# Rounded passes for the mixing and dense products of two batches

## The edit

The values' weights of four heads lie in 512 columns of `v_hi` and `v_lo`. When the last value projection of the second half that reads them is done, the place is free. There GpSimd now writes high and low parts of: the mixing map of batch 0 and of batch 1, the transposed rows that are mixed, the dense weights, and the transposed rows that go into the dense product: seven splits of 128x512. TensorE then computes mixing and dense product of batches 0 and 1 in three rounded passes. GpSimd centres the dense weights in unit 17 and no longer in unit 19. Batches 2 and 3 keep the plain products.

```diff
+        def split_left(n):
+            return [w[:, :, n * PIECE:n * PIECE + DM] for w in (v_hi, v_lo)]
+
+        def split_right(n):
+            return [w[:, :, n * PIECE + DM:(n + 1) * PIECE] for w in (v_hi, v_lo)]
+
+        MIX_AT = {0: 0, 2: 1}
+        DENSE_WEIGHTS, DENSE_ROWS = 2, {0: 2, 2: 0}
...
+            def split_mix(part):
+                i, n = part
+                pe.wait_ge(mix_split, i // 2 + 1)
+                pe.wait_ge(x1_split, i // 2 + 1)
+                columns, rows_T = split_left(MIX_AT[i]), split_right(MIX_AT[i])
+                for m in range(n):
+                    for k in range(KT):
+                        mm = three_passes(bank_b[i][:, m * DM:(m + 1) * DM],
+                                          [x[:, k, m * P:(m + 1) * P] for x in rows_T], [w[:, k, :] for w in columns],
+                                          k == 0, k == KT - 1)
+                mm.then_inc(xm_ready, n)
+
             def cross_mix(part):
                 i, n = part
-                pe.wait_ge(x1_summed, 4 if i < 4 else 4 + 2 * (i // 2 - 1))
+                if i in MIX_AT:
+                    return split_mix(part)
+                pe.wait_ge(x1_summed, 4 + 2 * (i // 2 - 1))
...
             def dense(part, m):
                 i = part[0]
-                if part == B0:
-                    pe.wait_ge(weight_centred, KT + 1)
+                if part in (B0, B1):
+                    pe.wait_ge(dense_split, 1)
+                    pe.wait_ge(x2_split, i // 2 + 1)
+                    weights, rows_T = split_left(DENSE_WEIGHTS), split_right(DENSE_ROWS[i])
+                    for k in range(KT):
+                        three_passes(bank_b[i][:, m * DM:(m + 1) * DM], [x[:, k, m * P:(m + 1) * P] for x in rows_T],
+                                     [w[:, k, :] for w in weights], k == 0, False)
+                    return
...
+            def split_part(places, src):
+
+                nonlocal highs
+                high, low = places
+                pool.tensor_copy(high, src).then_inc(parts_high, 1)
+                highs += 1
+                pool.wait_ge(parts_high, highs)
+                return pool.tensor_tensor(low, src, high.bitcast(F32), ALU.subtract)
+
+            def split_mixing(part):
+
+                i = part[0]
+                place = MIX_AT[i]
+                pool.wait_ge(v_ready, HALF + 4 * place + 4)
+                pool.wait_ge(mix_centred, BATCH)
+                split_part(split_left(place), mix_T[:, i // 2, :, :]).then_inc(mix_split, 1)
+
+            def split_x1(part):
+                pool.wait_ge(x1_summed, 4)
+                split_part(split_right(MIX_AT[part[0]]), x1_T(part)).then_inc(x1_split, 1)
+
+            def split_dense():
+                pool.wait_ge(v_ready, HALF + 4 * DENSE_WEIGHTS + 4)
+                pool.wait_ge(weight_centred, KT + 1)
+                split_part(split_left(DENSE_WEIGHTS), ffn_w[:, :, 0:DM]).then_inc(dense_split, 1)
+
+            def split_x2(part):
+                pool.wait_ge(x2T_copied, end(part))
+                if part == B1:
+                    pool.wait_ge(xm_ready, end(B0))
+                split_part(split_right(DENSE_ROWS[part[0]]), x2_T(part)).then_inc(x2_split, 1)
...
                 if p == 13:
                     add_own()
+                if p == 17:
+                    centre_weights()
+                if p == 18:
+                    split_mixing(B0)
                 if p == 19:
-                    centre_weights()
+                    split_x1(B0)
+                if p == 22:
+                    split_mixing(B1)
+                if p == 23:
+                    split_x1(B1)
+                if p == 26:
+                    split_dense()
+                if p == 27:
+                    split_x2(B0)
+                if p == 28:
+                    split_x2(B1)
```

More of the change, by code:

```diff
@@ L211, in build @@
             sem(n) for n in ("xm_ready", "x2_summed", "x2T_ready", "x2T_copied"))
+        parts_high, mix_split, x1_split, dense_split, x2_split = (
+            sem(n) for n in ("parts_high", "mix_split", "x1_split", "dense_split", "x2_split"))
         mix_mean, mix_own, mix_centred = sem("mix_mean"), sem("mix_own"), sem("mix_centred")
@@ L1301, in centre_mix @@
                 last.then_inc(mix_centred, 1)
+            highs = 0
+            def split_part(places, src):
[23 more added lines that the diff above has]
+                split_part(split_right(DENSE_ROWS[part[0]]), x2_T(part)).then_inc(x2_split, 1)
             def add_own():
```

## The computation

```python
x = _layernorm(x + _L0_attn_ref(x, L0_attn_w_qkv, L0_attn_w_o))          # 16 heads of 128, window 64
x = _layernorm(x + _L0_xattn_ref(x, ctx_1024, Wq, bq, Wk, bk))            # x_m = einsum('bln,bmn->blm', x, attention)
x = _layernorm(x + _L0_ffn_ref(x, weight, gate_w, A_w, B_w))              # out = x @ weight.T, plus 16 * lora
```

## Where the time went without the edit

| | before |
|---|---|
| time, median of 3 | 311.14 us |
| profiled execution | 310.72 us |
| its span in the trace | 308.7 us |
| TensorE busy (matmul) | 301.8 us, 98% |
| TensorE weight loads | 260.9 us, 85% |
| VectorE busy | 245.5 us, 80% |
| ScalarE busy | 211.6 us, 69% |
| GpSimd busy | 168.3 us, 55% |
| chain of waits that ended last | 96% TensorE |
| granted TensorE clock, mean | 0.995 |

### Its profile

How to read it: one execution, slowest core, us unless ns; L and a number is a source line. 1 busy time by engine, 2 the same in 40 slices (tenths; PEclk the granted TensorE clock), 3 DMA queues, 4 the chain that set the end, 5 groups by cost and what they waited for, 6 DMA issues and landing times.

```text
span 308.7 us, 5650 instructions
## 1 busy us (share of the span) xinstructions
PE 301.8 (98%) x1660; PEld 260.9 (85%) x1660; DVE 245.5 (80%) x835; ACT 211.6 (69%) x678; POOL 168.3 (55%) x169
## 2 busy tenths in 40 slices
PE   8999999999999999999999999999999999999992
PEld 6699989988888888888888888888888888898781
DVE  2867867989989898779778987878898788594583
ACT  3576777777788887676766576766656685668272
POOL 1875467758474676778675436436454352431132
PEclk9999999999999999999999999999999999999997
DMA  7562032124160211121111100111010010000002
GB/s 232 172 230 59 17 104 80 56 89 123 38 204 34 70 36 68 36 68 34 37 35 36 34 25 12 34 35 36 34 36 29 7 35 2 1 2 1 34 34 70
DMA packets 11006, 17.91 MB, mean 58 GB/s; under 512 B 1248, under 2 KB 3808, under 8 KB 10976
## 3 DMA queue, kind: packets, MB, share of 16 engines
q1 hardware_dynamic: 10544, 17.15, 17.6%
q10 hardware_dynamic: 432, 0.39, 0.4%
HBM read 16.49 MB, written 1.05 MB: 57 GB/s over the span
## 4 chain that ended last, share of the span: by engine, by line
PE 96%; DMA 2%; DVE 1%; POOLq 0%; issue 0%; SPq 0%; ACT 0%; POOL 0%
PE bank_y L323 15%; PE bank_q L323 14%; PE bank_v L323 14%; PE bank_k L323 13%; PE bank_o L450 7%; PE bank_s L420 7%; PE bank_s L418 5%; PE bank_o L452 5%; PE bank_o L435 2%; PE bank_o L436 2%; DMA rope<-x_T_dram 2%; PE bank_v L555 1%; PE bank_v L522 1%; PE bank_v L487 1%; PE bank_v L559 1%; PE bank_v L538 1%
## 5 line engine op out<-in xcount | busy, mean ns | idle before, releaser
L1014 ACT ACTIVATE probs<-masked,nmin 128x128 f32<-128x128 f32 x128 | 50.4, 395 | 58.6 <-issue 30.1
L1238 POOL TENSOR_TENSOR qk_lo<-stage,qk_hi 128x512 fp32r<-128x512 f32 x31 | 39.9, 1287 | 79.9 <-ACT qk_hi L978 79.9
L741 DVE CUSTOM_DVE_ANT_0 masked<-bank_s,mask 64x128 f32<-64x128 f32 (+1 forms) x192 | 50.4, 288 | 1.4
L1254 POOL TENSOR_TENSOR qr<-rope 128x512 f32<-128x512 f32 x32 | 41.4, 1294 | 3.9 <-DVE rope L730 3.9
L1254 POOL TENSOR_TENSOR kr<-rope 128x512 f32<-128x512 f32 x32 | 41.5, 1296 | 1.7 <-DVE rope L730 1.7
L1024 ACT ACTIVATE probs<-probs,rinv 128x128 f32<-128x128 f32 x128 | 40.8, 391 | 0.7 <-DVE rinv L762 0.2
L726 DVE TENSOR_TENSOR rope<-bank_q,cosT 128x512 f32<-128x512 f32 x32 | 22.1, 691 | 16.6 <-PE bank_q L323 12.5
L420 PE MATMUL bank_s<-kr,qr 128*128 128x192 f32 x128 | 31.4, 327 | 0.0
L323 PE MATMUL bank_v<-v_hi,x_hi 128*128 128x512 f32 (+1 forms) x72 | 29.6, 411 | 0.0
L766 DVE TENSOR_TENSOR head_lo<-bank_o,head_hi 128x512 fp32r<-128x512 f32 x32 | 22.1, 692 | 8.1 <-ACT head_hi L1004 7.3
L323 PE MATMUL bank_q<-x_hi,qk_hi 128*128 128x512 f32 x60 | 26.1, 434 | 0.0
(11 more groups left out here) (231 smaller groups left out, 821.6 us busy)
## 6 DMA issues: line engine op xcount, KB each, us to landing
stage<-w_qk_dram SPq DMA_DIRECT2D x31, 256.0 KB, 2.9
stage<-w_v_dram SPq DMA_DIRECT2D x8, 256.0 KB, 2.8
stage<-w_o_dram SPq DMA_DIRECT2D x8, 256.0 KB, 2.9
acc<-x_T_dram SPq DMA_DIRECT2D x3, 512.0 KB, 5.0
rope<-x_T_dram SPq DMA_DIRECT2D x2, 256.0 KB, 4.1
acc<-ctx_T_dram SPq DMA_DIRECT2D x2, 256.0 KB, 5.0
out_dram<-acc SPq DMA_DIRECT2D x2, 256.0 KB, 3.4
ffn_w<-ffn_T_dram SPq DMA_DIRECT2D x1, 392.0 KB, 4.0
```

The source lines that it names most:

```text
L741: return dve.tensor_tensor_reduce(cols(masked[rows, b, o:o + S0]), scored, cols(mask[rows, o:o + S0]), -SCALE, 3e38, ALU.add, ALU.min, nmi ...
L1014: last = act.activation(probs[:, u % 2, b, o], masked[:, b, o], ACT.Exp, bias=nmin[:, b, c:c + 1], scale=-1.0, accum_out=rsum[:, 2 * b + c ...
L1238: pool.tensor_tensor(qk_part(qk_lo, u), staged(u % 2), qk_part(qk_hi, u).bitcast(F32), ALU.subtract).then_inc(lo_done[u % 2], 1)
L1254: pool.tensor_tensor(dst[:, u % 2, :], rope[:, n, :], rope[:, n + 1, :], ALU.add).then_inc(rotated, 1)
```

## A guess before measuring

TensorE was taken to bound the kernel, with 96% of the chain of waits. Four blocks saving about 0.28 us each gave 311.14 - 1.12 = 310.0 us; a tenth for new waits made 310.1 us, between 309.4 and 311.4 us.

## Timing with the edit

About level: a run takes 0.35% more time than it did.

| | before | after |
|---|---|---|
| time, median of 16 runs each | 310.91 us (310.57 to 311.55) | 312.05 us (311.62 to 312.59) |
| ratio to before, 95% interval | | 1.0035 (1.0028 to 1.0042) |
| span of the profiled execution | 308.7 us | 309.8 us |
| VectorE busy | 245.5 us | 249.0 us, in 835 instructions as before |
| GpSimd busy | 168.3 us | 181.3 us |

The busy time of VectorE rose by 3.5 us, though its program did not change: that is the line to start from.

The account below looks back on a forecast made before the run.

Parts of the forecast that it names:

- The gain of the passes: Mixing and dense product of batches 0 and 1 on TensorE: twelve rounded passes, 1.44 us, replace four products, 1.72 us, per block.
- The cost of a split: Each of seven added GpSimd splits, a copy and a subtraction of 128x512 at 1.28 us each, takes about 2.6 us.
- The one way to a slower kernel that the forecast named: GpSimd's copy costs twice its subtraction: 3.9 us splits overrun the slack in seven units, 3.5 us of waits, 313.5 us; slower 0.12.
- GpSimd's slack: Rotated keys ready at 213.73 us, scores begin at 217.10 us: 3.4 us to spare, a split fits with 0.8 us left.
- so TensorE should not wait: The product needs its split later in the unit than the scores, so TensorE should wait for neither.
- a tenth of a microsecond set aside for new waits: Allowance for new waits of TensorE, taken back from the forecast gain of 1.12 us.

## Afterwards

### Why the prediction was wrong

Main cause: two of the seven new GpSimd splits pushed GpSimd's rotations of queries and keys onto VectorE's ranking of the gates, a few small operations with both operands in SBUF. Of these, a product of two columns stood still until the rotation of the queries ended (1.14 us; 0.16 us where no rotation runs), and a comparison until that of the keys ended (1.37 us; 0.28 us where none runs), in each of two units. VectorE then came late with the heads' remainder, the low part of the attention output, for which TensorE's transposes wait. TensorE, which bounds the kernel, lost 2.1 us in three of the 32 units of its loop, and that outweighed the gain of 1.1 us. With these two splits one unit earlier, and nothing else altered, the kernel took 309.95 us (312.05 us with the change, 310.93 us before); with the two splits alone added to the kernel before, 313.1 us; with the splits where the change has them and the ranking's operands moved to PSUM, 309.75 us.

- **The gain of the passes: right.** Forecast were 0.28 us for each of four blocks, 1.12 us in all, as three rounded passes take less time than one plain product (0.36 us against 0.43 us). The mixing block of batch 1 took 1.43 us and not 1.72 us, and without the standstill, in the two ways just named, the kernel was 0.98 us and 1.18 us faster than before.
- **The cost of a split: too high, on the safe side.** The copy was taken to be as long as the subtraction, 2.6 us together. The copy took 0.61 us, the split 1.9 us. The one way to a slower kernel that the forecast named, a copy of twice the subtraction's length, did not happen: the copy took less than half of the subtraction's 1.30 us. The kernel became slower by another way.
- **GpSimd's slack: right, and not enough.** The forecast compared the time of the rotated keys with that of the scores, found 3.4 us to spare, and concluded that TensorE would wait for neither rotations nor splits. It did not wait for them: the rotated keys were there 1.3 us before the scores. It waited for VectorE.
- **The step that failed** is what the forecast made of this: "so TensorE should not wait", with a tenth of a microsecond set aside for new waits. The new waits took 2.1 us. The forecast took the slack of GpSimd's own results for the slack of its place in time. A 1.9 us split also moves what follows on GpSimd by 1.9 us, and the forecast did not look at which VectorE operations stood in the new place. The trace of before had the sign: the same product of two columns took 0.46 us there, and ended at 213.74 us, where the rotation of the keys ended (213.73 us). VectorE's slack was not read either: 1.18 us from the heads' remainder to the transposes, against 1.76 us that VectorE became late.

The Trainium skill, page "SBUF — State Buffer", section "Who interferes with whom", states the rule: "A DVE instruction with two SBUF inputs contends with a GpSimd instruction that reads SBUF", and the section calls this contention "an exclusive lock". Beside GpSimd's additions of 128x512 the traces agree: a comparison took 1.37 us with both operands in SBUF and 0.28 us with one in PSUM. Beside a GpSimd operation of two columns they show no hold, though by the sentence quoted there would be one (last section); there the measurement decides.

### What to carry to other kernels

Before work is put on GpSimd, look at what the work behind it will run beside on VectorE: an operation of a few columns with both operands in SBUF can be held for a GpSimd operation of 1.3 us. VectorE durations that grow where the program did not change, and that end where a GpSimd operation ends, show it. The list of semaphore waits does not: it named VectorE as what TensorE waited for, and not GpSimd. Moving two of the added splits by one unit, or one operand of each ranking operation to PSUM, turned a loss of 1.1 us into a gain of about as much.

### What the runs showed of the hardware that was not expected

- A rounding copy of 128x512 on GpSimd took 0.61 us, less than half of a subtraction of the same size (1.30 us).
- Not every GpSimd operation held the ranking. At the end of the changed kernel the gates of batch 2 are ranked, with both operands in SBUF, while GpSimd computes a reciprocal deviation of two columns, and the product and the comparison took 0.16 us and 0.28 us. So the standstill is shown beside additions of 128x512 and beside nothing smaller:

```profile
297.32 0.71 POOL L1313 TENSOR_TENSOR rstd<-spread,power 128x2 f32<-128x2 f32 x1
297.39 0.16 DVE L896 TENSOR_TENSOR ebias<-nlmax,rstd 128x2 f32<-128x2 f32 x1
297.67 0.28 DVE L901 TENSOR_TENSOR before<-gates_sb 128x128 f32<-128x128 f32 x1
```

- Another kind of VectorE operation was held too. In the kernel with the ranking's operands in PSUM, the choice of the gates' weights for batch 1 (128x8, both operands in SBUF) took 0.58 us in place of 0.16 us and ended at 258.44 us, where the rotation of the keys ended (258.42 us). TensorE did not wait for it.
